# A selective scan between two gated networks: VectorE's four gate products of a segment stand one unit later in its order

## The edit

VectorE's table entry for the gate products goes from units 12, 15, 20, 21 to units 13, 16, 21, 22. VectorE's instructions stay the same; the four products of each segment stand behind the scans (and, where VectorE weighs, the weighing) of one unit more. Units 13 and 22 are weighed by VectorE, units 16 and 21 by GpSimd. No other engine's order changes.

```diff
@@ AT @@
         "tanh_s": (13, 16, 21, 22),
...
         "conv": (2, 3, 5, 6),
-        "gate": (12, 15, 20, 21),
+        "gate": (13, 16, 21, 22),
         "finish": (1, 17),
```

## The computation

```python
xn = resid * rsqrt(mean(resid * resid) + eps) * norm_w
skip = einsum('bld,ed->ble', xn, skip_w)          # 512 inner channels
x = silu(conv_b + causal 4-tap convolution of einsum('bld,ed->ble', xn, in_w))
delta = softplus(x @ wd1.T @ wd2.T + wd2_b)
Bm, Cm = x @ wB.T, x @ wC.T                       # 16 states
h = exp(delta * A) * h + (delta * x) * B          # over the sequence, per channel and state
y = sum over states of h * C, plus W_D * x
out = (y * silu(skip)) @ out_w.T
```

## Where the time went without the edit

| what | value |
|---|---|
| time, median of 3 runs | 1376.14 us (1375.34 to 1376.44) |
| the profiled execution: its own time, its span | 1379.75 us, 1377.8 us |
| VectorE (DVE) busy | 1149.1 us, 83% of the span |
| TensorE (PE) busy | 1127.1 us, 82% |
| GpSimd (POOL) busy | 872.5 us, 63% |
| ScalarE (ACT) busy | 736.7 us, 53% |
| GpSimd idle before its drives, before its weighings | 4.1 us, 42.1 us |

### One profiled run, no edit

One profiled execution on the slowest core, in us unless ns is written; L12 is line 12 of the kernel. 1 busy time (PEld: TensorE's weight loads), 2 busy tenths in 40 slices (PEclk: granted clock), 3 DMA queues, 4 the chain that ended last, 5 costly groups with the idle time before them and its releaser, 6 DMA issues. The chain is left out here.

```text
span 1377.8 us, 10889 instructions
## 1 busy us (share of the span) xinstructions
PE 1127.1 (82%) x2880; PEld 488.0 (35%) x2880; DVE 1149.1 (83%) x1628; ACT 736.7 (53%) x1267; POOL 872.5 (63%) x390
## 2 busy tenths in 40 slices
PE   3999975778778789878878877877886967799997
PEld 2444432223233333324324333332432422434433
DVE  4656575499999999999999999999999989756646
ACT  2554434757645656745656564565665434355442
POOL 0000000799989998998998999899899997000000
PEclk9999995799999999999999999999998989999998
DMA  5000000444534444453353444345435442000001
GB/s 199 0 1 1 0 0 1 145 146 138 169 127 150 152 153 141 140 178 123 124 183 126 152 152 150 127 130 181 146 124 183 153 152 77 0 0 0 31 31 61
DMA packets 46940, 146.47 MB, mean 106 GB/s; under 512 B 4448, under 2 KB 13280, under 8 KB 46880
## 3 DMA queue, kind: packets, MB, share of 16 engines
q1 hardware_dynamic: 46384, 144.96, 31.8%
q10 hardware_dynamic: 496, 0.82, 0.2%
HBM read 141.05 MB, written 4.72 MB: 106 GB/s over the span
## 5 line engine op out<-in xcount | busy, mean ns | idle before, releaser
L905 POOL TENSOR_TENSOR m_u<-m_dx,m_brow 128x1024 f32<-128x1024 f32 x256 | 597.4, 2360 | 4.1 <-DVE m_a_bank L988 3.8
L791 ACT ACTIVATE m_a_bank<-m_delta,m_negA 128x512 f32<-128x512 f32 x512 | 335.3, 683 | 186.5 <-DVE m_hc L1000 146.5
L1134 PE MATMUL m_y_bank<-m_hc,ident 128*128 128x512 f32 x640 | 326.1, 634 | 127.9 <-DVE m_hc L1000 127.8
L917 POOL TENSOR_TENSOR m_hc_pool<-m_hid,m_crow 128x1024 f32<-128x1024 f32 x96 | 226.2, 2356 | 42.1 <-DVE m_hid L988 41.5
L1134 PEld LDWEIGHTS m_y_bank<-m_hc,ident 128*128 128x128 f32 x640 | 117.7, 198 | 316.3 <-DVE m_hc L1000 205.6
L1000 DVE TENSOR_TENSOR m_hc<-m_a_bank,m_crow 128x512 f32<-128x512 f32 x320 | 202.6, 674 | 0.0
L988 DVE TENSOR_TENSOR_SCAN m_a_bank<-m_a_bank,m_carry,m_u 128x512 f32<-128x512 f32 x160 | 196.0, 1270 | 0.0
L926 POOL TENSOR_TENSOR m_dx<-m_delta,m_x 128x1024 f32<-128x1024 f32 x16 | 37.6, 2355 | 249.0 <-ACT m_delta L863 249.0
L988 DVE TENSOR_TENSOR_SCAN m_a_bank<-m_a_bank,m_u 128x512 f32<-128x512 f32 x160 | 186.3, 1210 | 0.0
L1134 PE MATMUL m_y_bank<-m_hc_pool,ident 128*128 128x512 f32 x384 | 182.5, 598 | 4.3 <-POOL m_hc_pool L917 4.3
L333 PE MATMUL f_bank<-f_state,w 128*128 128x512 f32 x384 | 182.5, 605 | 0.0
(11 more groups left out here) (111 smaller groups left out, 1167.7 us busy)
## 6 DMA issues: line engine op xcount, KB each, us to landing
m_brow<-bc_rows SPq DMA_DIRECT2D x128, 512.0 KB, 4.9
m_crow<-bc_rows SPq DMA_DIRECT2D x128, 512.0 KB, 4.0
x_tok<-x_in SPq DMA_DIRECT2D x4, 1024.0 KB, 8.4
out<-x_tok SPq DMA_DIRECT2D x3, 1024.0 KB, 4.4
w<-w_in SPq DMA_DIRECT2D x1, 1024.0 KB, 11.5
out<-x_tok SPq DMA_DIRECT2D x2, 512.0 KB, 3.0
w<-w_in SPq DMA_DIRECT2D x1, 750.0 KB, 10.4
w<-w_in ACTq DMA_DIRECT2D x1, 512.0 KB, 5.6
```

What stands on the lines that cost most here:

```text
L791: nc.scalar.activation(a_bank[K % 2][:, j, :], delta[:, i % 2, c, :], ACT.Exp, scale=negA[:, c, n:n + 1]).then_inc(S["a"], 1)
L905: nc.gpsimd.tensor_tensor(u[:, K % U_RING, :, :], dx[:, i % 2, 2 * q:2 * q + 2, :], brow[:, K // 2 % ROW_RING, K % 2, :].unsqueeze(1).to_b ...
L917: nc.gpsimd.tensor_tensor(hc_pool[:, before % POOL_RING, :, :], hid[:, before % POOL_RING, :, :], crow[:, K // 2 % ROW_RING, K % 2, :].uns ...
L1134: op = nc.tensor.matmul(y_bank[:, j, :], ident[:, :], source[:, before % ring, j, :], start=False, stop=K % PASS == PASS - 1)
```

## Forecast, written ahead of the run

The prediction took VectorE to bound the scan stage: 1376.1 us less 30.8 us of gate waits plus 8 us of new waits gave 1353 us, range 1346 to 1364.

## Timing with the edit

Run time went down by 1.2%.

The kernel after takes 1360.68 us (median of 4 runs, 1360.32 to 1361.13) against 1376.29 us before (median of 4, one execution more than in the table before): a ratio of 0.9883, with a 95% interval of 0.987 to 0.9895. That is faster by 14 to 18 us. The profiled execution of after took 1361.13 us, with a span of 1359.1 us. VectorE is busy for 1149.4 us (before 1149.1), GpSimd for 871.9 us (before 872.5): no work was saved, only idle time.

The account below looks back on a forecast made before the run.

Parts of the forecast that it names:

- where the waits lie, and that they are on the path: Scan stage: VectorE's 18 gate waits for ScalarE's tanh lie on the path; at most their 30.8 us go.
- the decay behind the projection's copy: Unit 13's scan, straight after unit 12's, would wait some 0.7 us for its decay; 8 us allowed in all.
- the longest wait: At a gate product: the 6.4 us wait would not be covered by the 3.44 us of work put ahead.
- GpSimd could go along: GpSimd idles some 46 us in two big groups, so follows a gain of 20 to 25 us without binding.
- The other side: Later work-bank release delays dt, softplus, decays; VectorE's decay waits grow 0.75 us in each of eight segments: 1382 us; slower 0.03.

## Review

### Why the prediction was right, and what it mis-sized

**The main cause.** VectorE bounds the scan stage (in each of its units ScalarE makes two decays, GpSimd a drive and VectorE two scans of them), and before the change it stood idle for 30.8 us in 18 waits at the gate products, because its order asked for the tanh of ScalarE one unit before ScalarE's order gave it. Behind the gate stood scans that were ready. Putting the gates one unit later filled the holes: the gate's waits fell to one of 2.9 us, other waits rose from nothing to 9.1 us, and 18.8 us of idle time went, against 18.7 us between the profiled spans and 15.6 us between the medians (1376.29 and 1360.68 us). With the old order kept, but the tanh taken out of what the gate waits for, the kernel took 1362.42 us, and 15.4 us of idle time went. That run shows that the lateness of the gate's input is the cause. It shows too that the tanh's place is not all of it: 9.3 us came back there as waits for TensorE's skip product, which the tanh is made of, so up to 9.3 of the 30.8 us would stand in the old order even with a tanh that takes no time. One unit more covers both.

The stage can be checked as a whole. From the start of the first scan to the start of the last product, VectorE's own work is nearly the same in all kernels, and the idle time makes the difference (the stage ends later than the 1150 us given ahead of the change; idle: the sum of VectorE's waits inside the stage, the 2.1 us at its end included):

| kernel | first scan to last product, us | length | idle | length less idle |
|---|---|---|---|---|
| before | 258.52 to 1175.13 | 916.6 | 32.9 | 883.7 |
| after | 259.00 to 1156.97 | 898.0 | 14.1 | 883.9 |
| only the first gate moved | 258.67 to 1161.87 | 903.2 | 18.6 | 884.6 |
| only the other gates moved | 257.58 to 1167.89 | 910.3 | 26.4 | 883.9 |
| old order, gate without tanh | 256.35 to 1158.02 | 901.7 | 17.5 | 884.2 |
| after, small delta-x product | 256.56 to 1146.94 | 890.4 | 7.9 | 882.5 |
| after, projection's copy later | 257.78 to 1154.78 | 897.0 | 13.3 | 883.7 |

**Right: where the waits lie, and that they are on the path.** The forecast took the gates' 30.8 us off as the upper bound of the gain and named the tanh in the next unit as the cause. Moving the first gate alone took 14.3 us of idle time away (1366.41 us), moving the other three 6.5 us (1372.48 us), all four together 18.8 us.

**Right in kind, too large in size: the decay behind the projection's copy.** The forecast said that unit 13's scan, now straight after unit 12's, would wait some 0.7 us for its decay, and allowed 8 us in all for such waits. It is 0.86 us in the even segments and 0.26 us in three odd ones, with the softplus's small ones 5.0 us. With the projection's copy one unit later the 4.2 us before unit 13 vanished, which shows the cause; the kernel took 1358.92 us.

**Right, but left out of the sum: the longest wait.** The forecast said that the wait of 6.4 us would not be covered by unit 13's 3.44 us. It became 2.9 us (this tanh, in the last segment, waits 7.3 us for GpSimd's additions). The sum had no term for it; by luck 5.0 + 2.9 = 7.9 fills the 8 us.

**Wrong: that GpSimd could go along.** The forecast reasoned that GpSimd idled some 46 us before its two big groups, and so would follow a gain of 20 to 25 us without becoming the bound. It gave 4.1 us back as waits of VectorE for drives, although it still idled 1.0 + 28.5 = 29.5 us in those two groups after the change. The idle time is not spread where it is needed: the even segments, whose scans need no carry and take 1.21 instead of 1.27 us each, leave GpSimd hardly any room. The rows of GpSimd's timeline that show idle time, kernel after, from the start of an even segment (483) into the odd one (595 on):

```profile
516.11 2.35 POOL L917 TENSOR_TENSOR m_hc_pool<-m_hid,m_crow 128x1024 f32<-128x1024 f32 x1 [2.92 <-DVE m_hid L988]
...
619.12 2.36 POOL L917 TENSOR_TENSOR m_hc_pool<-m_hid,m_crow 128x1024 f32<-128x1024 f32 x1 [1.10 <-DVE m_hid L988]
```

One gap of 2.92 us, and then none for more than 100 us. Engines' busy time in this even segment and in the odd one behind it, kernel after (stretch, its length, busy us and instructions of each engine, clock, DMA):

```profile
core 0: us, PE busy (x) PEld busy (x) DVE busy (x) ACT busy (x) POOL busy (x), PEclk, DMA share, GB/s
483.00:595.00 112.00, 95.03 (x226) 40.97 (x224) 109.43 (x126) 72.76 (x143) 108.79 (x49) 0.97 0.45 151
595.00:710.00 115.00, 94.34 (x226) 40.77 (x226) 114.59 (x137) 66.80 (x103) 109.80 (x49) 0.99 0.44 149
```

In the even one GpSimd is as busy as VectorE (108.8 and 109.4 us), and its one gap comes some 45 us before the two delta-x products, where it waits for a scan and cannot use the time for what comes behind. Before the change it had three gaps in this segment, 1.00, 2.94 and 0.80 us. The later pairs of segments look the same: in the even ones (111.7 us) VectorE is busy for 109.2 and GpSimd for 108.5 us, in the odd one (114.5 us) for 114.1 and 109.3 us. The lengths of this pair of segments, by the starts of their first scans, say the same:

| kernel | even segment, us | odd segment, us |
|---|---|---|
| before | 486.75 to 599.73: 112.98 | to 716.73: 117.00 |
| after | 483.22 to 594.97: 111.75 | to 709.48: 114.51 |
| after, projection's copy later | 481.02 to 592.73: 111.71 | to 707.25: 114.52 |
| after, small delta-x product | 480.24 to 590.57: 110.33 | to 705.07: 114.50 |

Taking VectorE's wait for the decay away left the even segment as long as it was, with the time moved to the wait for drives; taking 2 x 2.1 us of GpSimd's work away made it 1.4 us shorter (the kernel took 1352.87 us with that, and the waits for drives fell from 4.1 to 0.3 us). The odd segments are VectorE's alone.

**The remaining difference, 1353 forecast and 1360.7 measured.** The idle time that stayed or came back, 12.0 us instead of 8, is 4.0 us of the 7.7. Most of the rest is the base: the 30.8 us were read from an execution of 1379.75 us and taken off a median of 1376.14 us, 3.6 us lower. Taken off the traced execution, the idle time that went gives 1379.75 - 18.8 = 1360.95 us, and the traced execution of after took 1361.13. Where the traced execution of before spent its 3.6 us more than the median is not to be seen, since only one execution of that kernel was traced. One candidate shows in the other traces: with TensorE at its higher clock ahead of the stage, the first scan came 1.9 to 2.7 us earlier (at 256.35 and 256.56 us) than in the kernels before and after (258.52 and 259.00 us), whose clock was the lower one there. Whether the faster executions of before had that is open.

**The other side did not happen.** The forecast's way to a slower kernel was that the later release of the work banks delays the dt products, softplus and decays; it held against it that TensorE would be busy with its adding meanwhile. That did not hold: TensorE's weight loads for the dt products now stood idle for a gate product 7 times, 5.3 us in all, and never did before. ScalarE's waits for dt products rose with it, from 3.4 to 11.4 us, 1.1 us at the longest. But ScalarE had that room: it has no wait before the softplus in either trace, and in the traced segment softplus's table load follows the decays of its unit at once. A table load of 1.28 us stands on either side of the softplus, between the decays of units 20 and 21 and so ahead of the segment's third tanh; that this made that tanh late is not tested by a run of its own. The Trainium skill ("ScalarE activation tables: per-element evaluation and per-set limits", section "What a function is on this engine") puts such a load at 1283 ns. The trace agrees.

**What VectorE and GpSimd did not do to one another.** The Trainium skill ("SBUF — State Buffer", section "Who interferes with whom") says that VectorE does not contend with GpSimd when it reads at most one operand from SBUF and runs in none of the two-port modes. The scans here read one operand from PSUM and the other from SBUF. The trace agrees: in the kernel after two scans without a carry took 2.33 us together while GpSimd stood idle (at 513.71 us), and the same kind of pair 2.33 us beside its products (at 528.45 us). Their means are 1210 ns before and 1212 ns after, those of GpSimd's drives 2360 and 2355 ns, though both engines now do the same work in a shorter stage.

### What to carry to other kernels

Where an engine that bounds a stage waits for a result in the middle of its own order, look at what stands ready behind the wait and put the consumer behind it; one step of the software pipeline is often enough, and the longest such wait minus the length of what is put ahead tells what remains. Before counting the whole wait as gain, ask which waits the hole was hiding (here the decay, 5.0 of 30.8 us) and where the engine that comes second has its spare time, stretch by stretch and not as a sum: here it was as busy as the first in every other segment. And take a difference read from a trace off the time of the traced execution, not off the median of others: the trace gave 18.7 us here, the medians 15.6.

### What was not expected of the hardware

Executions of the kernel before are spread over 1375.3 to 1379.8 us, so a gain read from one trace can be a quarter of a per cent off. Part of such a spread can come from ahead of the stage: in seven traces the same products of the first projection ran at a granted clock of 0.50 or of 1.00, or of one and then the other, and the first scan came between 256.35 and 259.00 us. TensorE's additions of the states weighed by VectorE took 646 ns on average in place of 634, at a mean granted clock of 0.949 in place of 0.955; nothing on VectorE followed from it. Beyond that, VectorE's work in the stage came out between 882.5 and 884.6 us in seven kernels, so that its waits alone made the difference.
